# Second keys and second x^T behind the first maxima, warm-up on a constant, last transposes together

### Which function is being tuned?

```python
# x (8,256,256), ctx (8,256,128), 16 heads of 16, 8 experts with F = 704; all float32
x = x + tanh(g_xattn) * (softmax(q @ k.T / 4) @ v @ Wo + bo)   # q = layernorm(x) @ Wq + bq, k = ctx @ Wk + bk, v = ctx @ Wv + bv
h = layernorm(x)                                               # each expert owns 32 consecutive rows
x = x + tanh(g_ffn) * ((silu(h @ w1[e]) * (h @ w3[e])) @ w2[e])
```

### What does the change do?

The stationary and moving operand of the warm-up, and of the matmuls that add the shift, is a broadcast constant in place of a tile that VectorE fills, and there are 9 warm-up matmuls in place of 8. On TensorE the keys of group 1 and the transpose of the second x move behind the first four maxima and the first values; keys and queries of the second batch change places; both new orders go with new tenants of the banks and new orders on ScalarE and VectorE. The two halves of x^T, the keys and the queries (0, 1) change engines. The transposes of the second x2 come ahead of those of the first hidden products, and the last two transposes of hidden products stand together inside the first down product.

```diff
@@ -35,7 +35,7 @@
 EPS = 1e-5
 SCALE = float(DK) ** -0.5
 SMALL = 8
-WARM = 8
+WARM = 9
 NH = N // 2
 
 
@@ -52,7 +52,7 @@
 
         ident = sb("ident", [P, P])
         identb = sb("identb", [P, P], BF16)
-        ones = sb("ones", [P, 4 * P], BF16)
+        ones = nc.const_aps.tensor(1.0, [P, 4 * P], BF16)
         eps = sb("eps", [P, 1])
         mask = sb("mask", [P, PAR])
         bqm = sb("bqm", [P, DT, PAR])
@@ -112,24 +112,22 @@
 
 
         TENANTS = [
-            [("k", 0, 0), ("q", 0, 0), ("q", 1, 0), ("k", 1, 0), ("sT", 0), ("sT", 2), ("sT", 4), ("sT", 6),
-             ("up", 0)],
-            [("xT_half", 0), ("k", 0, 1), ("v", 0), ("max", 7), ("sT", 0), ("sT", 2), ("sT", 4), ("sT", 6)],
-            [("xT_half", 1), ("xT", 1), ("k", 1, 1), ("q", 1, 1), ("sT", 1), ("shift", 1), ("sT", 3), ("sT", 5),
-             ("sT", 7)],
-            [("q", 0, 1), ("max", 6), ("sT", 1), ("sT", 3), ("sT", 5), ("sT", 7)],
+            [("k", 0, 0), ("q", 0, 1), ("xT", 1), ("q", 1, 1), ("q", 1, 0), ("sT", 1), ("sT", 2), ("sT", 4),
+             ("sT", 6)],
+            [("xT_half", 0), ("q", 0, 0), ("k", 0, 1), ("k", 1, 1), ("sT", 1), ("sT", 2), ("sT", 4), ("sT", 6)],
+            [("xT_half", 1), ("k", 1, 0), ("sT", 0), ("shift", 1), ("sT", 3), ("sT", 5), ("sT", 7)],
+            [("v", 0), ("max", 7), ("sT", 0), ("sT", 3), ("sT", 5), ("sT", 7)],
             [("max", 0), ("max", 4), ("max", 8), ("max", 12), ("uT", 0), ("aT", 0), ("wo", 0), ("x2T", 0),
-             ("gate", 0), ("up", 1), ("hT", 1), ("gate", 3), ("down", 0)],
-            [("max", 1), ("shift", 0), ("max", 9), ("max", 13), ("shift", 2), ("shift", 3), ("uT", 1), ("aT", 1),
-             ("wo", 1), ("hT", 0), ("up", 2), ("hT", 2), ("hT", 3)],
-            [("max", 2), ("v", 1), ("max", 10), ("max", 14), ("gate", 1), ("x2T", 1), ("gate", 2), ("up", 3),
-             ("down", 1)],
-            [("max", 3), ("max", 5), ("max", 11), ("max", 15), ("u", 0), ("u", 1)],
+             ("gate", 0), ("up", 0), ("x2T", 1), ("gate", 2), ("up", 3), ("hT", 2), ("down", 1)],
+            [("max", 1), ("max", 5), ("v", 1), ("max", 9), ("max", 13), ("shift", 2), ("shift", 3), ("uT", 1),
+             ("aT", 1), ("wo", 1), ("up", 1), ("hT", 1), ("gate", 3), ("hT", 3)],
+            [("max", 2), ("shift", 0), ("max", 10), ("max", 14), ("gate", 1), ("hT", 0), ("up", 2), ("down", 0)],
+            [("max", 3), ("max", 6), ("max", 11), ("max", 15), ("u", 0), ("u", 1)],
         ]
 
 
         SCORED = [0, 1, 2, 3, 4, 5, 6, 7, 8, 9, 10, 11, 14, 15, 12, 13]
-        REDUCED = [0, 3, 1, 2, 6, 7, 4, 5, 10, 11, 8, 9, 15, 13, 12, 14]
+        REDUCED = [0, 1, 3, 2, 5, 7, 4, 6, 10, 11, 8, 9, 15, 14, 13, 12]
 
         def bank(*tile):
             return psum[:, [tile in held for held in TENANTS].index(True), :]
@@ -167,7 +165,7 @@
         w2_loaded = sems("w2_loaded", CHUNKS)
 
         ident_zero, ident_ready, identb_ready = sem("ident_zero"), sem("ident_ready"), sem("identb_ready")
-        ones_ready, eps_ready, mask_ready = sem("ones_ready"), sem("eps_ready"), sem("mask_ready")
+        eps_ready, mask_ready = sem("eps_ready"), sem("mask_ready")
         negmax_zero, v_ones = sem("negmax_zero"), sem("v_ones")
         g_grown, g_plus, g_inverse, tanh_done = sem("g_grown"), sem("g_plus"), sem("g_inverse"), sem("tanh_done")
         bias_done, res_ready = sem("bias_done"), sem("res_ready")
...
             grow_gates()
             log1(0)
             inv_std1(0)
+            copy_xT_half(0)
             keys(0, 0)
-            copy_xT_half(1)
             log1(1)
             inv_std1(1)
             copy_second_xT()
-            queries(0, 1)
             values(0)
-            keys(1, 1)
+            queries(1, 1)
+            keys(1, 0)
+            copy_shift(0)
             queries(1, 0)
-            copy_shift(0)
-            queries(1, 1)
             values(1)
+            exp(0)
             exp(1)
-            exp(0)
             copy_shift(1)
             exp(2)
             exp(3)
@@ -395,20 +392,19 @@
             sigmoid_inverse(1)
             log2(1)
             inv_std2(1)
+            copy_hT(1)
+            copy_last_hT(0)
             copy_last_hT(1)
-            copy_hT(1)
+            copy_hT(0)
             sigmoid_exp(2)
             sigmoid_ln(2)
             sigmoid_inverse(2)
             sigmoid_exp(3)
             sigmoid_ln(3)
             sigmoid_inverse(3)
-            copy_last_hT(3)
-            copy_hT(3)
 
         @block.vector
         def _(dve):
-            dve.memset(ones[:], 1.0).then_inc(ones_ready, 1)
             dve.memset(v_sb[:, :, :, :, DK:].rearrange("p b t h c -> p (b t h) c"), 1.0).then_inc(v_ones, 1)
             dve.wait_ge(ident_ready, 1)
             dve.tensor_reduce(mask[:], ident[:].rearrange("p (i r d) -> p r i d", i=QUAD, r=PAR), AX_XY, ALU.add)\
@@ -439,6 +435,13 @@
                 dve.scalar_tensor_tensor(out=qm[:, 0, r, :], in0=q_ps[0][0], scalar=bq[:, 0:1],
                                          in1=mask[:, r:r + 1].to_broadcast([P, P]), op0=ALU.add, op1=ALU.mult)\
                     .then_inc(qm_ready[0][0], 1)
+
+            def queries(b, g):
+
+                dve.wait_ge(q_done[b][g], 1)
+                dve.scalar_tensor_tensor(out=qm[:, DT * b + g], in0=q_ps[b][g].unsqueeze(1).to_broadcast([P, PAR, P]),
+                                         scalar=bq[:, g:g + 1], in1=mask[:].unsqueeze(2).to_broadcast([P, PAR, P]),
+                                         op0=ALU.add, op1=ALU.mult).then_inc(qm_ready[b][g], 1)
 
             def two_max(u):
                 half, i = divmod(u, QUAD)
@@ -533,39 +536,40 @@
                 dve.tensor_copy(hidT[:, b, c, 0:FT - 1, :], hT_ps[n][:, 0:FT - 1, :]).then_inc(hT_ready[n][0], 1)
 
             stats1(0)
+            join1(0)
             invert_gates()
-            join1(0)
             norm_half(1)
             norm_half(0)
             stats1(1)
             join1(1)
-            copy_xT_half(0)
+            copy_xT_half(1)
+            first_queries(0)
             norm_second()
-            first_queries(0)
-            keys(0, 1)
             first_queries(1)
+            queries(0, 1)
             dve.wait_ge(negmax_zero, 1)
             two_max(0)
+            two_max(1)
             two_max(3)
-            two_max(1)
+            keys(0, 1)
             two_max(2)
+            two_max(5)
+            two_max(7)
+            keys(1, 1)
+            two_max(4)
             two_max(6)
-            two_max(7)
-            keys(1, 0)
-            two_max(4)
-            two_max(5)
             two_max(10)
             two_max(11)
             two_max(8)
             two_max(9)
             two_max(15)
+            two_max(14)
             two_max(13)
             two_max(12)
             copy_shift(2)
-            two_max(14)
             invert(0)
+            divide(0)
             copy_shift(3)
-            divide(0)
             residual(0)
             stats2(0)
             join2(0)
@@ -576,20 +580,20 @@
             gate(0)
             residual(1)
             stats2(1)
+            join2(1)
             gate(1)
-            join2(1)
             hidden(0)
             norm2(1)
             hidden(1)
             copy_x2T(1)
-            copy_last_hT(0)
-            copy_hT(0)
             gate(2)
             hidden(2)
             gate(3)
             hidden(3)
+            copy_last_hT(3)
             copy_hT(2)
             copy_last_hT(2)
+            copy_hT(3)
             finish(0)
             finish(1)
 
@@ -608,7 +612,7 @@
 
             def warm(count):
                 for n in range(count):
-                    pe.matmul(psum[:, 6, :], ones[:, 0:P], ones[:], start=True, stop=True)
+                    pe.matmul(psum[:, 6, :], ones[:, 0:P], ones, start=True, stop=True)
 
             def maxima(*units):
                 need(max_done, max(REDUCED.index(u) for u in units) + 1)
@@ -817,23 +821,22 @@
                 if c == CHUNKS - 1 and tiles[-1] == FT - 1:
                     last.then_inc(down_done[b], 1)
 
-            need(ones_ready)
             warm(WARM)
             project_k(0, 0)
             transpose_x_half(0)
             transpose_x_half(1)
             project_q(0, 0)
-            project_k(0, 1)
-            transpose_second_x()
             project_q(0, 1)
             score_maxima(0, 1, 2, 3)
             project_v(0)
+            transpose_second_x()
+            project_k(0, 1)
+            project_k(1, 0)
+            project_q(1, 1)
+            score_maxima(4, 5, 6, 7)
             project_q(1, 0)
+            turn_shift(0)
             project_k(1, 1)
-            score_maxima(4, 5, 6, 7)
-            turn_shift(0)
-            project_q(1, 1)
-            project_k(1, 0)
             project_v(1)
             score_two(0, 1)
             score_maxima(8, 9, 10, 11)
@@ -863,17 +866,18 @@
             project_out(1)
             gate_up(0, 1)
             gate_up(1, 1)
+            transpose_x2(1)
```

(16 more changed lines are left out.)

### What did one profiled run look like?

The page is one execution under the profiler, slowest core; times in us unless marked ns, Lnnn a source line. Parts: engine busy times, 40 slices in busy tenths (PEclk is TensorE's granted clock), DMA queues, the critical chain, the costliest instruction groups (busy, mean ns, idle before and its releaser), DMA issues.

```text
span 54.3 us, 1389 instructions; the slowest of 8 cores (53.3 to 54.3 us)
## 1 busy us (share of the span) xinstructions
PE 47.0 (87%) x584; PEld 27.7 (51%) x584; DVE 27.5 (51%) x63; ACT 25.9 (48%) x53; POOL 4.0 (7%) x15
## 2 busy tenths in 40 slices
PE   0999869999999299996999589999999999999900
PEld 0334348777965197764767263364444435546400
DVE  3845545396991997933205522449890178130030
ACT  4431524448847909447859731982333970004000
POOL 4640000000000058000000000000000000000000
PEclk9999999999999999999999999999999999999999
DMA  0699979999999999999999999963000000002002
GB/s 0 153 144 235 207 222 305 299 314 320 311 283 330 312 359 355 361 318 342 333 347 314 227 254 287 293 139 97 27 6 0 12 0 0 0 0 92 5 0 97
DMA packets 4262, 10.44 MB, mean 192 GB/s; under 512 B 480, under 2 KB 1632, under 8 KB 4000
## 3 DMA queue, kind: packets, MB, share of 16 engines
q1 hardware_dynamic: 4256, 10.36, 65.7%
HBM read 10.10 MB, written 0.26 MB: 191 GB/s over the span
## 4 chain that ended last, share of the span: by engine, by line
PE 70%; DMA 10%; ACT 7%; DVE 4%; SPq 3%; issue 1%
PE psum L789 19%; PE psum L815 10%; DMA w_sb<-in_early 10%; PE psum L683 6%; PE psum L720 6%; ACT probs L290 5%; PE psum L748 5%; PE psum L771 4%; PE psum L799 4%; PE psum L672 4%; PE psum L644 3%; PE psum L711 3%; PE psum L664 3%; PE psum L763 1%; PE psum L778 1%
## 5 line engine op out<-in xcount | busy, mean ns | idle before, releaser
L448 DVE TENSOR_REDUCE negmax<-psum 128x2 bf16<-128x512 f32 x16 | 10.2, 692 | 3.3 <-PE psum L683 3.2
L789 PE MATMUL psum<-w,x2T 128*32 128x352 f32 x128 | 10.3, 462 | 0.1
L290 ACT ACTIVATE probs<-psum 128x1024 f32<-128x1024 f32 x8 | 7.9, 1023 | 3.2 <-PE psum L720 3.2
L789 PEld LDWEIGHTS psum<-w,x2T 128*32 128x32 f32 x128 | 3.7, 109 | 5.1 <-issue 4.2
L683 PE MATMUL psum<-ks,qm 32*128 32x256 f32 x64 | 5.7, 393 | 0.0
L720 PE MATMUL psum<-qm,ks 32*128 32x256 f32 x64 | 5.2, 376 | 0.0
L748 PE MATMUL psum<-probs,v_sb 128*32 128x128 f32 x128 | 4.5, 276 | 0.4 <-ACT probs L290 0.4
L611 PE MATMUL psum<-ones 128*128 128x512 bf16 x8 | 3.6, 631 | 1.5 <-DVE ones L411 1.5
L683 PEld LDWEIGHTS psum<-ks,qm 32*128 32x128 f32 x64 | 4.0, 184 | 0.6 <-issue 0.3
L815 PE MATMUL psum<-w2a,hidT 128*32 128x256 f32 x64 | 4.2, 382 | 0.0
L748 PEld LDWEIGHTS psum<-probs,v_sb 128*32 128x32 f32 x128 | 3.2, 109 | 1.6 <-ACT probs L290 0.8
(11 more groups left out here) (87 smaller groups left out, 62.4 us busy)
## 6 DMA issues: line engine op xcount, KB each, us to landing
w<-in_w SPq DMA_DIRECT2D x16, 352.0 KB, 10.3
w2a<-in_w2a SPq DMA_DIRECT2D x2, 1024.0 KB, 17.9
w2b<-in_w2b SPq DMA_DIRECT2D x2, 384.0 KB, 20.5
wo_sb<-in_wo SPq DMA_DIRECT2D x1, 384.0 KB, 10.7
out<-fin SPq DMA_DIRECT2D x2, 128.0 KB, 1.7
kin_sb<-in_early SPq DMA_DIRECT2D x1, 192.0 KB, 3.6
w_sb<-in_early SPq DMA_DIRECT2D x1, 192.0 KB, 5.3
x_sb<-in_early SPq DMA_DIRECT2D x1, 132.0 KB, 2.1
```

Of the source, the lines that this page charges most:

```text
L290: act.activation(probs[:, n].rearrange("p i t r q -> p (i t r q)"), sT_ps[n].rearrange("p i c -> p (i c)"), ACT.Exp, scale=SCALE).then_inc ...
L448: dve.tensor_reduce(both, max_ps[u], AX_X, ALU.max, negate=True).then_inc(max_done, 1)
L789: last = pe.matmul((gate_ps, up_ps)[t][n][rows, :], x2T[:, b, k, rows], w13[:, c, k, e, t, :], start=(k == 0), stop=(k == DT - 1))
```

### What were the times without the change?

| | before |
|---|---|
| time, median of 3 runs | 55.91 us |
| profiled execution, own time | 56.06 us |
| its span, slowest core (7) | 54.3 us |
| spans of cores 0 to 7 | 53.8, 53.5, 53.3, 53.3, 53.9, 54.2, 53.6, 54.3 us |
| granted TensorE clock, mean | 0.998 |
| PE / DVE / ACT / POOL busy | 87% / 51% / 48% / 7% |
| PE share of the chain that ended last | 70% |

### What did the forecast say?

The prediction took one TensorE chain, started by w_sb's arrival on the slowest core and a fixed 46.4 us long, as the bound. Gains of 0.1 us (exponentials) and perhaps 0.1 (front) took 55.91 to 55.7 us, range 55.2 to 56.2.

### What happened to the run time?

The edit hardly moved the run time (-0.35%).

Over 22 runs each the kernel before took 55.89 us and the changed one 55.70 us; the ratio is 0.9965, with a 95% interval of 0.995 to 0.998. The forecast was 55.7 us, in a range of 55.2 to 56.2.

What follows compares the result with a forecast made beforehand.

Steps and rivals of the forecast that it cites:

- two small gains: Whole kernel: 0.1 us from the exponentials and perhaps 0.1 us at the front on cores whose w_sb is not last.
- the last transposes: TensorE's end: no wait from 40.2 to 51.6 us, so moving the transposes of the gated products removes none.
- Where the chain starts: First matmul on w_sb: slow cores cannot start earlier; a ninth warm-up matmul of about 0.43 us fills the 0.5 gained.
- the front: Start of TensorE's chain: perhaps 0.1 us saved on cores whose w_sb is not last.
- The early reordering: Up to the first scores at 15.3 us: same TensorE work in another order; maxima some 0.8 us sooner relieve VectorE only.
- The slips that the prediction feared: Handovers (group 1 keys, second x^T, bank of max 6): each slipping 0.2 us shifts the chain 0.5, giving 56.4 us.
- The exponentials: ScalarE's first two exponentials: turning their order round saves some 0.1 us; the 0.91 us wait for the shift stays.
- The x2 transposes: Second batch's x2 transpose, put first: finds its input ready at 38.96 us, just in time.

### Why the time came out as predicted, and by which step it did not

The prediction was 55.7 us and the kernel takes 55.70, yet the gain came from a step that the prediction had at zero. The agreement is luck: the 0.29 us that it missed at the end, less the 0.09 us that it missed early, happens to equal the 0.2 us that it had put on two small gains, of which one was 0.06 us and given back at once, and the other was not seen.

**The failed step: the last transposes.** The prediction said that TensorE runs without a wait from 40.2 to 51.6 us, so that moving the transposes of the gated products together removes nothing. There was no wait, but there was a cost that is counted as busy. Those transposes fill the 128x128 array while each matmul of the products around them uses 32 columns of it. A visit of the wide shape among the narrow ones costs 0.29 us for its two changes of shape, about 0.12 of it in front and 0.17 with the group and behind it. The kernel before visits the wide shape twice in its tail, between gate-and-up and down products and again between down products; the changed kernel visits it once. The stretch from the second batch's gate-and-up products to the last down matmul fell from 11.40 to 11.11 us on all cores. That is the main cause of the measured outcome, and it was shown from both sides: with this move alone in the kernel before, the stretch was 11.11 us and the ratio 0.9945 (0.9891 to 0.9998); with this move and the engines of its copies put back in the changed kernel, it was 11.40 us. With the two sets of transposes parted again by one third of a down product, all else kept, it was 11.40 too and the ratio 1.000, and 11.90 when they were spread over three visits, 0.19 of that being a new wait for a copy. Wide matmuls of an identity that nobody reads cost 0.31 to 0.33 us beyond their own length for each visit, and narrow ones of 128x32 nothing. The Trainium skill, TensorEngine Tiling (Array Packing), Tiling Modes, Key Properties, states that changing the tiling mode drains TensorE. By that sentence a cost is paid at each change, and the traces agree, with 0.29 us for the two changes of a visit; that the engine empties in this time they do not show directly.

**Where the chain starts.** The prediction said that the slow cores wait for w_sb, the load with the weights of the second head group, before and after, and that the warm-up on a constant gains nothing there. After the change the first matmul on w_sb still waits for it on four of the eight cores, 0.71 us on core 7, and it starts at 7.34 us in the mean of the eight cores where it was 7.37 before. With the warm-up alone changed in the kernel before, the mean was 7.22, within the scatter of other kernels with this warm-up (7.11 to 7.43), and the ratio was 0.9999 (0.9955 to 1.0042). The 0.1 us that the sum had from the front is neither shown nor ruled out.

**The early reordering.** The prediction said that the same work in another order takes the same time up to the first pair of scores. Nearly: the stretch from the first matmul on w_sb to those scores took 7.40 us on six cores and 7.30 on two, and after the change 7.49, with 7.6 on two cores. On core 5, one of these two, the second half of the first maxima waited for the second half of the first queries, which VectorE now makes behind the norm of the second x: TensorE spent 1.22 us on those sixteen matmuls and not 1.07. The other 0.09 stands between the end of the second maxima and the first scores, 2.10 us where it was 2.01; the bfloat16 matmuls that turn the shift now stand between float32 products there and no longer right behind the maxima, but that this is the cause was only read from the traces, not tried. The slips that the prediction feared did not come; on core 5 the keys that now wait behind three maxima were ready at 11.75 us for matmuls at 11.90.

**The exponentials.** Turning the order of ScalarE's first two exponentials round was to save 0.1 us. The stretch from the first scores to the matmul that waits for the next shift fell by 0.06 (3.63 to 3.57), with the wait of 0.91 us for the shift unchanged as said; that the turned order did this was not tried by itself. The following stretch up to the first x2 transpose gave 0.06 back (12.37 to 12.43). Of this, 0.05 stands where maxima and scores alternate, between the second pair of shift matmuls and the first weighted values (1.25 to 1.30 us on core 5); its cause stays open.

**The x2 transposes.** The prediction said that the transposes of the second x2, put first, find their input just in time. They do: on core 5 the input is ready at 38.19 + 0.41 = 38.60 us and they start at 38.67, without a wait. All matmuls in that place are wide transposes, before and after, so no change of shape goes away there, and the stretch fell by only 0.02 (1.28 to 1.26).

**The sum.** Along TensorE's chain the stretches changed by -0.29 us at the end, +0.09 early, -0.06 and +0.06 in the middle and -0.02 at the x2 transposes: -0.22 us, against -0.20 by the ratio of 0.9965.

### What carries over to other kernels?

A TensorE that is busy without a wait can still be shortened by its order: group the matmuls by the shape of their weights in the array, and give each visit of another shape a price, here 0.29 us, measured for float32 matmuls of the whole array among those of 32 columns. To find such a price, compare the start-to-start time of equal groups by what follows them (0.43 us before their own kind, 0.54 before a wide transpose, 0.57 between two groups of them); the column of busy time does not show it (0.62 us for the same eight records either way). In a kernel whose slowest core is set by a late load, cut the trace at landmarks on every core: most pieces repeat to 0.02 us where the start of the chain scatters by 0.95 us between cores (6.94 to 7.89 before).

### What did the runs show of the hardware that was not expected?

- A visit of whole-array matmuls among matmuls of 32 columns costs 0.29 us for float32 transposes, the same for groups of one, two, three and six, and 0.31 to 0.33 for plain float32 matmuls, the same for two and for six.
- Weight loads of 32-column matmuls start 0.21 to 0.26 us ahead of their matmul behind their own kind, and with it (45.70 and 46.51 us) at a change to or from the whole array.
- Four column groups run side by side: with the same moving operand of 128 columns, 0.0275 us for each record of 128x32 in turn, and 0.1125 for each of 128x128, a factor of 4.1.
- The Trainium skill, TensorE: Matmul & The Clock Gate, Part 3, gives a measured speedup of 2.38x for three column tiles with a moving operand of 512 columns. This case, with four column groups in turn and 128 columns, has the factor of 4.1 just named.
- A float32 transpose is one record, 0.11 us to the next start in a row of them, where a float32 matmul of the same shape is two, 0.225 us together.
